# Another order for the expert pieces, a bounds check on the rows, and a later place for the addition to the output

**Profile.** How to read it: one execution, slowest core, us unless ns; L and a number is a source line. 1 busy time by engine, 2 the same in 40 slices (tenths; PEclk the granted TensorE clock), 3 DMA queues, 4 the chain that set the end, 5 groups by cost and what they waited for, 6 DMA issues and landing times.

```text
span 1647.4 us, 23554 instructions; the slowest of 8 cores (1627.5 to 1648.5 us)
## 1 busy us (share of the span) xinstructions
PE 1322.4 (80%) x8034; PEld 676.1 (41%) x8189; DVE 437.4 (27%) x807; ACT 557.0 (34%) x639; POOL 530.0 (32%) x544
## 2 busy tenths in 40 slices
PE   2699879999999889979799587785977967466885
PEld 1254225666566545434344243342433423222332
DVE  5363982222221246613311011110110110000111
ACT  5355847888889422221011011110111111111110
POOL 5061971221010322300403244342542543223341
PEclk9899999999999999999999798897997988778898
DMA  9667679998989997696456979888888797989883
GB/s 242 136 156 109 90 103 111 116 113 99 165 116 156 134 223 206 191 185 110 77 90 174 171 141 219 139 212 146 146 211 143 139 227 135 222 146 237 137 204 51
DMA packets 67333, 252.42 MB, mean 153 GB/s; under 512 B 36840, under 2 KB 40952, under 8 KB 49016
## 3 DMA queue, kind: packets, MB, share of 16 engines
q0 software_dynamic: 56832, 208.86, 73.6%
q1 hardware_dynamic: 10392, 42.06, 8.1%
HBM read 1019.96 MB, written 80.26 MB: 668 GB/s over the span
## 4 chain that ended last, share of the span: by engine, by line
PE 47%; DMA 30%; POOL 6%; issue 6%; DVE 4%; ACT 4%; another core or an unknown queue 2%; DVEq 0%; ACTq 0%; POOLq 0%; SPq 0%
DMA sb<-rgu,ixg 23%; PE PS L493 16%; PE PS L527 8%; PE PS L344 6%; PE PS L326 5%; PE PS L236 4%; PE PS L316 3%; ACT A_T L1103 3%; DMA W<-wkvdT 2%; DMA dw<-sdn 2%; PE PS L404 2%; POOL sb L1377 1%; POOL K L1284 1%; POOL K L1285 1%
## 5 line engine op out<-in xcount | busy, mean ns | idle before, releaser
L493 PE MATMUL PS<-sb,hTr 128*128 x1442 | 364.0, 412 | 179.4 <-DMA sb<-rgu,ixg 177.1
L493 PEld LDWEIGHTS PS<-sb,hTr 128*128 128x128 bf16 x1472 | 152.7, 104 | 379.1 <-issue 237.6
L1103 ACT ACTIVATE A_T<-PS,ebias 128x1024 bf16<-128x1024 f32 x256 | 265.4, 1112 | 54.9 <-PE PS L326 52.9
L1377 POOL DMA_INDIRECT sb<-rgu,ixg x176 | 174.5, 991 | 320.7 <-PE PS L493 266.7
L1141 ACT ACTIVATE t<-PS 128x512 f32<-128x512 f32 x62 | 37.0, 597 | 603.2 <-PE PS L493 566.6
L976 DVE TENSOR_TENSOR a_tm<-t,PS 128x512 bf16<-128x512 f32 x62 | 42.6, 687 | 497.6 <-ACT t L1141 491.3
L527 PE MATMUL PS<-dd,aT 128*128 128x512 bf16 x713 | 166.8, 384 | 8.6 <-DMA dd<-dnb,ixd 7.3
L344 PE MATMUL PS<-V,A_T 128*128 128x129 bf16 x2048 | 164.1, 220 | 10.7 <-DVE AO L681 9.5
L344 PEld LDWEIGHTS PS<-V,A_T 128*128 128x128 bf16 x2048 | 137.9, 98 | 75.9 <-issue 20.1
L326 PE MATMUL PS<-q,K 128*128 128x512 bf16 x470 | 142.7, 378 | 11.2 <-issue 5.8
L1275 POOL DMA_DIRECT2D dnb<-rdn x128 | 63.0, 493 | 250.1 <-DMA dnb<-rdn 248.2
(11 more groups left out here) (233 smaller groups left out, 1275.5 us busy)
## 6 DMA issues: line engine op xcount, KB each, us to landing
dnb<-rdn POOLq DMA_DIRECT2D x128, 256.0 KB, 8.9
x_in<-x_perm SPq DMA_DIRECT2D x16, 1024.0 KB, 8.0
x_ot<-x_perm SPq DMA_DIRECT2D x8, 1024.0 KB, 10.3
gu<-sgu POOLq DMA_DIRECT2D x8, 1024.0 KB, 16.7
out<-x_ot SPq DMA_DIRECT2D x8, 1024.0 KB, 9.5
out<-eo POOLq DMA_DIRECT2D x8, 1024.0 KB
WoT<-woT POOLq DMA_DIRECT2D x1, 6144.0 KB, 43.6
sb<-rgu POOLq DMA_DIRECT2D x3, 2048.0 KB
```

The source lines that it names most:

```text
L493: mm = e.matmul(PS0[:, b0 + n * 512:b0 + (n + 1) * 512], tok[:, kk * P:(kk + 1) * P], w, start=(kk == 0), stop=(kk == 15))
L1103: e.activation(t["A_T"][g % 4][:, :], PS0[:, (g % 2) * 1024:(g % 2 + 1) * 1024], AF.Exp, bias=t["ebias"][:, h:h + 1], scale=SCL).then_inc( ...
L1377: e.indirect_dma_start(out=k.sb[:, side - SB0:side - SB0 + 16384].bitcast(BF16), out_offset=None, in_=d["rgu"][:, :], in_offset=bass.Indir ...
```

**Timings so far.**

- time, median of 3: 1660.51 us (1658.7 to 1660.88)
- the profiled execution: 1650.17 us
- span of its cores: 1627.5 to 1648.5 us
- span on the page (core 0): 1647.4 us
- TensorE busy: 1322.4 us, 80%
- ScalarE, GpSimd, VectorE busy: 557.0, 530.0, 437.4 us
- software DMA queue: 208.86 MB, 73.6% of 16 engines' span
- largest DMA share of the chain that ended last: gate and up gathers, 23%

**Computes.**

```python
logits = ht @ router_w                      # 8 experts
topv, topi = jax.lax.top_k(softmax(logits), 2)
w_dense = zeros.at[arange(t)[:, None], topi].set(topv / sum(topv))
g = einsum('td,edf->tef', ht, w_gate)       # D = 2048, F = 1024
u = einsum('td,edf->tef', ht, w_up)
eo = einsum('tef,efd->ted', silu(g) * u, w_down)
moe = einsum('te,ted->td', w_dense, eo)
sh = silu(ht @ sw_gate) * (ht @ sw_up) @ sw_down
return moe + sh
```

**Patch.** In the table of indices, the spacing of the pieces goes from 6 to 4 and their order is turned: of an expert with n blocks, the next expert's piece x was gathered in block floor(x·n/6), and is now gathered in block floor((3-x)·n/4). The gather of rows and the addition to the output get a bounds check at the last token, so that empty places move nothing (the first two gathers of rows have none). In the routed rounds the addition of block i-1 is issued behind the gate and up gathers of round i; it was the first thing issued there.

```diff
-        e.tensor_scalar(t["fst"][:, :], t["fst"][:, :], 6.0, None, ALU.mult).then_inc(rg.h, 1)
+        e.tensor_scalar(t["fst"][:, :], t["fst"][:, :], 4.0, None, ALU.mult).then_inc(rg.h, 1)
...
-        e.scalar_tensor_tensor(d4, d4, 6.0, m4, ALU.is_lt, ALU.mult).then_inc(rg.h, 1)
+        e.scalar_tensor_tensor(d4, d4, 4.0, m4, ALU.is_lt, ALU.mult).then_inc(rg.h, 1)
...
-    e.iota(t["io4"][:, :], [[1, 4]], base=0, channel_multiplier=0, allow_small_or_imprecise_dtypes=True)
+    e.iota(t["io4"][:, :], [[-1, 4]], base=3, channel_multiplier=0, allow_small_or_imprecise_dtypes=True)
...
+    lim, lim_dn, lim_tok = e.to_reg(NE * 512 - 1), e.to_reg(NE * 256 - 1), e.to_reg(NTOK - 1)
...
             e.indirect_dma_start(out=d["out"][:, :],
                                  out_offset=bass.IndirectOffsetOnAxis(ap=t["tki"][:, i - 8:i - 7], axis=0),
-                                 in_=t["eo"][i % 2][:, :], in_offset=None,
+                                 in_=t["eo"][i % 2][:, :], in_offset=None, bounds_check=lim_tok, oob_is_err=False,
                                  compute_op=ALU.add).then_inc(ld[f"eo{i % 2}"], 16)
...
     for i in range(NB):
-        if i >= 1:
+        if 1 <= i <= 8 or i == NB - 1:
             give(i - 1)
...
-            if i >= 8:
+            rows = bass.IndirectOffsetOnAxis(ap=t["tki"][:, n - 8:n - 7], axis=0)
+            if i < 8:
+                e.indirect_dma_start(out=t["hg"][n % 2][:, :], out_offset=None, in_=d["hd"][:, :],
+                                     in_offset=rows).then_inc(ld[f"hg{n % 2}"], 16)
+            else:
                 e.wait_ge(s["t_hT"], 2 * (i - 8) + 2)
-            e.indirect_dma_start(out=t["hg"][n % 2][:, :], out_offset=None, in_=d["hd"][:, :],
-                                 in_offset=bass.IndirectOffsetOnAxis(ap=t["tki"][:, n - 8:n - 7], axis=0),
-                                 ).then_inc(ld[f"hg{n % 2}"], 16)
+                e.indirect_dma_start(out=t["hg"][n % 2][:, :], out_offset=None, in_=d["hd"][:, :],
+                                     in_offset=rows, bounds_check=lim_tok, oob_is_err=False,
+                                     ).then_inc(ld[f"hg{n % 2}"], 16)
...
             if i >= 8:
                 ahead(i - 8)
+            if i >= 9:
+
+                give(i - 1)
```

More of the change, by code:

```diff
@@ L1365, in give @@
                                  out_offset=bass.IndirectOffsetOnAxis(ap=t["tki"][:, i - 8:i - 7], axis=0),
-                                 in_=t["eo"][i % 2][:, :], in_offset=None,
+                                 in_=t["eo"][i % 2][:, :], in_offset=None, bounds_check=lim_tok, oob_is_err=False,
                                  compute_op=ALU.add).then_inc(ld[f"eo{i % 2}"], 16)
-    lim, lim_dn = e.to_reg(NE * 512 - 1), e.to_reg(NE * 256 - 1)
     def ahead(r):
```

**After the run.** Run time went down by 7.0%.

The changed kernel took 1544.41 us (median; 1659.61 us for the kernel before on the same chip). The ratio is 0.9304, with a 95% interval of 0.9254 to 0.9353: 115 us less, and twice the 57 us that were forecast. The profiled execution took 1545.1 us.

A forecast was written before the change was run, and what follows sets the result against it. Expert weights bind the routed rounds, through a queue with gaps. Order 42 to 63 us, empty places 1 to 2 a cycle, the end 2, addition's place near zero: 1,660 less about 57 gives 1,603 us, between 1,565 and 1,640.

The forecast's parts named there:

- The bound: Routed rounds: expert weights bind; TensorE idle 177 of 1,647 us for gate and up pieces, yet the queue has gaps.
- The order: Routed rounds: fetching pieces 3 and 2, then 1, then 0 gives back 42 to 63 us.
- seven cycles: About seven 90 us stretches on the path, each 76 us of queue work and 14 us idle, 6 to 9 recoverable.
- the second: Reason for the order: pieces fetched over three rounds fill the queue in every round; no size of its own.
- the term for the empty places: Output and row traffic in the queue: leaving out empty places saves perhaps 1 to 2 us a cycle.
- 2 us at the end: Last addition, about 6.6 us of queue after TensorE is done: a partly empty block may save 2 us.
- The place of the addition: Routed rounds: moving the addition behind the gathers reorders the same bytes and delays down gathers by one addition: near zero.
- way to the other side: Routed rounds: longer transfers take back idle time, down weights come 2 to 3 us late per expert: 1,675 us; slower 0.07.
- The same bytes in another order: Later addition in the routed rounds: it only reorders the same bytes in the queue, so near zero.
- The sum: Whole kernel: 1,660 less about 57 us, for a forecast of 1,603 us.

The follow-up runs named there:

- the first four kernels: Against the kernel before: order and spacing alone, 0.9631; bounds checks alone, 0.9751; later addition alone, 0.9977; order, spacing and bounds checks with the addition at its old place, 0.9421.

**Why the forecast had the direction right and half of the size.**

The main cause, stated outright: the routed rounds wait for one DMA queue, and all three parts of the change act on it. Turning and spreading the pieces took about 61 us off when it was done alone (ratio 0.9631), leaving out the empty places 41 us alone (0.9751). The two together took 97 us off on one chip and 101 us on another, and the later addition 14 us on top of them (0.9391 to 0.9306 on the second chip). 101 and 14 us are the measured 115.

**The bound was read rightly.** The prediction said that TensorE waits for the gate and up weights in the routed rounds, and that the queue nevertheless has gaps. On core 4 TensorE sat idle 178.8 of 1,643 us there before and 103.4 us after, and the DMA share of core 2, which fell to 0.76 between bursts, is 0.99 to 1.03 from 1200 to 1440 us.

**The order was sized rightly as a sum, and partly by luck.** The prediction let each of seven cycles give back 6 to 9 of its 14 idle us, 42 to 63 us in all, and held the queue's 76 us of work in a cycle fixed. 61 us were measured. But the share of 6 to 9 in 14 had no working behind it, and both halves came out otherwise: with order and spacing alone the queue's idle time in the routed rounds fell from 126 to 40 us (means of eight cores), and its work for the same bytes rose from 636 to 661 us. Two errors of opposite sign nearly cancelled.

**Of the two reasons given for the order, the second isn't enough by itself.** The reasons were that waits for pieces not used yet would stand late in a round, and that the queue would be filled in every round. With the spacing alone, which spreads the pieces evenly but still fetches the first-used first, the kernel took 1654.46 us against 1659.03 us (ratio 0.998, the interval includes 1). The second round of an expert still stalled 15.5 and 5.7 us at its first two pieces, and the queue stayed idle for 121 us. A count guards both sides, so whichever piece is fetched in an expert's first round is waited for in its second, used or not. If that is piece 0, TensorE stops at the start of the round, and with it the release of the next gathers. Whether the turned order would do without the new spacing is open.

The Trainium skill, "DMA: Bandwidth & Descriptors", Rules for kernel authors, advises to issue a transfer early and to wait on its semaphore late. The traces agree, and add that a shared count can move the wait earlier than the use: before, TensorE stood 12.92 us at the start of a round for a piece that this round didn't use.

**The step that failed is the term for the empty places.** The prediction gave them 1 to 2 us in each of seven cycles, 7 to 14 us in all, and perhaps 2 us at the end, without a working; they measured 41 us. Its own row priced them: the last addition of one block kept the queue busy for 6.6 us. The empty places are 896, seven whole blocks, and seven times 6.6 us is 46 us of queue work for the additions alone, without the row gathers. Even their share of the bytes, 5% of the seven times 76 us of work, would have given 27 us. The traces show 61 us less work with these rows left out (661 to 600 us, on one chip). Since the queue is what TensorE waits for, most of it came off the time.

**The place of the addition was sized at near zero, and that held only for the change made alone.** Alone it measured a ratio of 0.9977, with 1 inside the interval. The prediction's way to the other side, down weights that arrive late behind the addition, was real there: they cost TensorE 30.6 us of idle time on core 4 instead of 7.2 us, against 15 us won at the pieces. With order and bounds checks in place this cost is 0.1 to 5.4 us, the win at the pieces remains, and the part is worth 14 us. "The same bytes in another order" was right about the queue's work (600 and 601 us) and wrong as a reason for zero: the queue's idle time fell from 66 to 46 us, and on core 0 GpSimd stood ready for the next gather 81 times instead of 46.

**The rest of the way to the other side was real too, and too small.** The prediction feared that eight cores fetching without pause would stretch each transfer and so take back the idle time, for 1,675 us. With the bounds checks in both kernels, on one chip, turning and spreading the pieces raised the queue's work for the same bytes from 574 to 600 us and cut its idle time from 148 to 65 us: about a third of the gain was taken back, not all of it. What makes the transfers longer was not separated.

**The sum doesn't quite follow from its terms.** 42 to 63, 7 to 14 and 2 us add up to 51 to 79 us, with 65 us in the middle; the prediction took 57. With 65 us the forecast would have been 1,595 us, still 51 us above the measured time.

**The clock gave back some of it, and had no term.** With shorter stalls, the mean of a gate and up product of core 4 fell from 416 to 401 ns, 17.8 us of busy time, while the mean granted clock of core 2 rose from 0.922 to 0.952. Between the two profiled executions core 4 became 99.5 us shorter: 75.4 us of idle time before the gate and up products, these 17.8 us, and 5.6 us of waits for down weights make 98.8 of them.

**What to carry to other kernels.**

Where one semaphore guards the buffer in use and the buffer being filled, every prefetch is also a wait in the next round. Fetch first what is used last, so that the wait falls late in the round, and count such waits before adding bandwidth. On a queue that sets the time, price each kind of transfer by the time it holds the queue, taken from a stretch where it runs alone; here that gave 46 us, the share of the bytes 27 us, and 41 us were measured for the additions and row gathers together. When a change fills a queue's gaps, expect its work to grow: here a third of the idle time won went there. And a part that measures nothing alone can be worth having behind another: test it against its neighbour in the final kernel, on the same chip.

**What the runs showed of the hardware.**

- An addition to the output is dear for its bytes. 1.05 MB of it, alone in the queue, took 6.6 us of DMA share (0.86 and 0.45 of two 5 us windows), which is 160 GB/s of busy time. Where down weights, which are gathered without a change of type, had just been issued, 324 to 328 GB/s were moved at a DMA share of 0.93 to 1.01. A stretch in which TensorE waited for gate and up gathers, which turn f32 into bf16, showed 210 GB/s counted at the SBUF side, at shares of 0.98 and 1.02; what else was in the queue then was not separated.
- A row left out by the bounds check isn't quite nothing: 896 rows left out in two kinds of transfer came with 1,792 more packets under 512 B, and the packet total stayed at 67,333.
- The queue's work for the same bytes grows when its gaps are filled: 574 to 600 us on one chip (means of eight cores), with the idle time down from 148 to 65 us.
- The two chips differed in their dies. On the one that ran the first four kernels, cores 4 to 7 were longer. In the run with the bounds checks alone, cores 0 to 3 spanned 1588.7 to 1603.9 us and cores 4 to 7 1601.5 to 1621.8 us, at nearly the same clock (0.934 to 0.936 and 0.930 to 0.937). The metric is the slowest core, so on such a chip a change shows through the longer die. The kernel with order, spacing and bounds checks had a ratio of 0.9421 on this chip and 0.9391 on the other, with intervals that overlap. The 14 us of the addition's place are told from two kernels on one chip.
